# Normalising attention probabilities on GpSimd: one broadcast product over four heads, or four per-head scalar multiplies

### Which function is being tuned?

```python
# x: (8, 512, 128); 16 heads of 64, one shared K and V head; 8 experts, top 2
x = x + 0.5 * moe_ffn(layernorm(x))
x = x + attention(layernorm(x))      # the stage in which the change acts
x = x + 0.5 * moe_ffn(layernorm(x))

def attention(x):
    q = (x @ Wq) per head * 64 ** -0.5;  k, v = split(x @ Wkv)
    sim = q @ k.T + bias             # relative position bias, then a causal mask
    attn = softmax(sim)              # (8, 16, 512, 512)
    return (attn @ v) @ Wout + bout
```

### What does the change do?

POOL multiplies each head's block of probabilities with that head's scalar in each partition, in an instruction of its own, so four instructions take the place of one over the four heads. The semaphore that PE waits on counts four for each unit. The instruction is a TENSOR_SCALAR with a pointer to the scalar, where it was a TENSOR_TENSOR with a broadcast second operand. The schedule's costs are not touched, so the order of tasks on each engine is the same.

```diff
-        NORM, BOUT = counted("pool", ("N",)), counted("pool", ("BO",))
+        NORM, BOUT = counted("pool", ("N",), HG), counted("pool", ("BO",))
...
                         gp.wait_ge(rsum_done, RSUM["R", b, n])
-                        pv = prob[n % 8][:]
-                        g.tensor_tensor(out=pv, in0=pv, in1=rsum[:, n % 8, :].unsqueeze(2).to_broadcast([P, HG, (n % QT + 1) * P]),
-                                        op=ALU.mult).then_inc(norm_done, 1)
+                        for h in range(HG):
+                            pv = prob[n % 8][:, h, :]
+                            g.tensor_scalar(pv, pv, rsum[:, n % 8, h:h + 1], None, ALU.mult).then_inc(norm_done, 1)
```

### What does the profiler show before the change?

The page is one execution under the profiler, slowest core; times in us unless marked ns, Lnnn a source line. Parts: engine busy times, 40 slices in busy tenths (PEclk is TensorE's granted clock), DMA queues, the critical chain, the costliest instruction groups (busy, mean ns, idle before and its releaser), DMA issues.

```text
span 1186.5 us, 24013 instructions
## 1 busy us (share of the span) xinstructions
PE 966.5 (81%) x7158; PEld 810.5 (68%) x7158; DVE 792.2 (67%) x2693; ACT 661.9 (56%) x1714; POOL 603.7 (51%) x450
## 2 busy tenths in 40 slices
PE   1525999927898999889998989998899981999970
PEld 1524999926666776667876767776676761999970
DVE  4672222238888889998879898788887885233326
ACT  1201333317788788668887778877778862233320
POOL 2143454447778654448544358444467472355543
PEclk9996999977999999999999999999999995899995
DMA  6897788821786774100000000000000001777746
GB/s 203 125 99 253 208 209 212 188 70 35 113 125 102 113 118 69 21 10 28 1 2 1 1 15 24 1 2 1 1 20 20 1 19 29 196 208 207 208 135 198
DMA packets 105947, 106.50 MB, mean 90 GB/s; under 512 B 10034, under 2 KB 77748, under 8 KB 105824
## 3 DMA queue, kind: packets, MB, share of 16 engines
q1 hardware_dynamic: 96720, 86.41, 31.8%
q0 software_dynamic: 9104, 18.57, 7.4%
HBM read 65.22 MB, written 40.24 MB: 89 GB/s over the span
## 4 chain that ended last, share of the span: by engine, by line
PE 55%; DVE 20%; issue 8%; DMA 6%; ACT 6%; POOL 3%; SPq 1%; another core or an unknown queue 1%; DVEq 0%; POOLq 0%; ACTq 0%
PE bank L1358 11%; PE bank L1368 10%; PE bank L1447 8%; PE bank L1431 7%; PE bank L1424 6%; PE bank L1425 4%; PE bank L1454 3%; DVE prob L1248 3%; ACT prob L866 2%; DVE qst L1236 2%; POOL yg L754 2%; DMA yg<-y_dram,pos_row 2%; PE bank L1350 1%; DVE x_sb L1205 1%; ACT pT L873 1%
## 5 line engine op out<-in xcount | busy, mean ns | idle before, releaser
L779 POOL TENSOR_TENSOR prob<-prob,rsum 128x512 f32<-128x512 f32 (+3 forms) x128 | 296.4, 2324 | 260.2 <-DVE rsum L1255 259.5
L866 ACT ACTIVATE prob<-prob,negmax 128x384 f32<-128x384 f32 (+3 forms) x512 | 282.4, 553 | 77.9 <-DVE negmax L1248 76.0
L1248 DVE CUSTOM_DVE_ANT_0 prob<-bank,bias_tab 128x384 f32<-128x384 f32 (+3 forms) x512 | 234.5, 486 | 44.5 <-PE bank L1425 42.2
L824 ACT ACTIVATE hT<-bank 128x512 f32<-128x512 f32 x144 | 86.0, 597 | 256.9 <-PE bank L1358 256.9
L1424 PE MATMUL bank<-kst,qst 128*128 128x256 f32 (+2 forms) x512 | 195.3, 391 | 34.3 <-DVE negmax L1248 19.5
L1431 PE MATMUL bank<-ident,prob 128*128 128x128 f32 x1280 | 188.7, 276 | 3.8 <-POOL prob L779 1.9
L1447 PE MATMUL bank<-pT,vst 128*64 128x256 f32 x1280 | 169.5, 395 | 6.9 <-DVE pT L1261 2.3
L1112 DVE COPY yo<-bank 128x128 f32<-128x128 f32 x144 | 42.0, 292 | 196.1 <-PE bank L1368 179.4
L1431 PEld LDWEIGHTS bank<-ident,prob 128*128 128x128 f32 x1280 | 152.4, 142 | 28.0 <-issue 12.3
L1425 PE MATMUL bank<-kst,qst 128*128 128x256 f32 (+2 forms) x512 | 163.5, 328 | 0.0
L1358 PE MATMUL bank<-xrT,w1t 128*128 128x128 f32 x1152 | 156.0, 279 | 2.9 <-DMA w1t<-L_ffn_fc_w 2.2
(11 more groups left out here) (215 smaller groups left out, 1381.9 us busy)
## 6 DMA issues: line engine op xcount, KB each, us to landing
w1t<-L_ffn_fc_w SPq DMA_DIRECT2D x144, 256.0 KB
slot_dram<-fill SPq DMA_DIRECT2D x15, 975.0 KB
bias_dram<-hg SPq DMA_DIRECT2D x1, 5120.0 KB, 54.7
xr<-slot_dram SPq DMA_DIRECT2D x72, 65.0 KB
y_dram<-yo SPq DMA_DIRECT2D x72, 64.0 KB
bias_tab<-bias_dram SPq DMA_DIRECT2D x1, 4096.0 KB, 13.7
in_tile<-y_dram SPq DMA_DIRECT2D x8, 512.0 KB, 4.9
slot_dram<-fill SPq DMA_DIRECT2D x2, 1040.0 KB
```

Of the source, the lines that this page charges most:

```text
L779: g.tensor_tensor(out=pv, in0=pv, in1=rsum[:, n % 8, :].unsqueeze(2).to_broadcast([P, HG, (n % QT + 1) * P]), op=ALU.mult).then_inc(norm_d ...
L824: a.activation(hT[:, n % 2, :], bank[2 + n % 2][:], ACT.Gelu).then_inc(gelu_done, 1)
L866: a.activation(prob[n % 8][:, h, :], prob[n % 8][:, h, :], ACT.Exp, scale=-1.0, bias=negmax[:, i % 8:i % 8 + 1], accum_out=lsum[:, n % 8, ...
L1248: v.tensor_tensor_reduce(out=prob[n % 8][:, h, :], in0=BANK_OF["S", b, n, h][:, 0:w], in1=bias_tab[:, HG * (n // QT) + h, SEQ - w:SEQ], sc ...
```

### What were the times without the change?

| | |
|---|---|
| median of 3 runs | 1192.65 us (1189.17 to 1194.64) |
| profiled execution, its own time | 1188.2 us |
| its span in the trace | 1186.5 us |
| busy: PE, DVE, ACT, POOL | 966.5, 792.2, 661.9, 603.7 us |
| from 345 to 1000 us: PE, DVE, ACT, POOL busy | 591.5, 555.4, 504.4, 355.9 of 655 us |
| L779 on POOL, 128 instructions | 296.4 us busy, 260.2 us idle before them |
| PE granted clock from 345 to 1000 us | 0.92 to 1.00 |

### What was predicted before the run?

PE and DVE were taken to set attention's pace. Shorter holds would give DVE some 25 us back, a third counted as 8 us: 1192.65 - 8 gives about 1184 us, range 1172 to 1195 us.

### Faster or slower?

Change in run time: +9.6%.

The changed kernel takes 1305.68 us (median of 10 runs, 1300.45 to 1308.73), the kernel before 1191.62 us beside it (10 runs, 1184.39 to 1194.64). The ratio is 1.0957, 95% interval 1.0934 to 1.0981: 114 us slower. The profiled execution took 1299.29 us, its span is 1297.6 us.

A forecast was written before the change was run, and what follows sets the result against it.

The forecast's parts named there:

- The new form costs POOL 2.2 to 3.8 us for a widest unit.: On POOL in attention: four scalar multiplies of 512 columns, with one input stream fewer, take 2.2 to 3.8 us against 3.6.
- the sum, which put nothing for POOL: Whole kernel: 1192.65 us less 8 us for shorter DVE holds gives about 1184 us, with no cost for POOL.
- The bound that did come from rows, 4 x 1.04 = 4.2 us: On POOL: at the product's measured rate, four instructions of 512 columns take 4.2 us in place of 3.6.
- PE waits only 1.9 us for the product, so its speed is hardly on the path, and either length fits the idle time before the products.: PE and POOL in attention: either unit length, 4.2 or 2.2 to 3.8 us, fits POOL's 139.6 us idle before the widest products.
- Small DVE instructions stand still while a product runs; with four short ones they wait for the rest of one, at most about 1 us, and DVE gets 25 us back.: DVE in attention: holds cost an estimated 45 us; waits shrink from up to 3.6 us to about 1, returning some 25 us.
- The rival that POOL would keep DVE out through all four: DVE beside POOL's four instructions: held through all of them, time stays at 1192 us; chance 0.35 for within 0.5%.
- Those holds are worth 8 us of the kernel, a third of what DVE gets back.: Chain of waits in attention: PE work takes up most of what DVE frees, so a third is counted, 8 us.
- The other side: over twice the product's time per column, 1225 us.: POOL's scalar form: widest unit 7 us or more, POOL fills, PE waits, DVE held longer; 1225 us, chance 0.09 for slower.

### Why was the prediction wrong?

The prediction was 1184 us, faster, with a range of 1172 to 1195 us; the kernel takes 1305.7 us, against 1191.6. The main cause is that a TENSOR_SCALAR on POOL takes 2.50 ns a column and 0.29 us fixed, while the product with a broadcast operand takes 1.67 ns and 0.19 us. A unit of four heads of 512 columns so takes 6.2 us instead of 3.6, and the static order asks for it before it is done: PE's transposes waited 120.7 us for POOL where they had waited 1.9. With the order of tasks rebuilt for the slower units that wait was 1.0 us, and the same scalar multiplies took 1200.8 us against 1189.4.

- *The new form costs POOL 2.2 to 3.8 us for a widest unit.* This step failed, and with it the sum, which put nothing for POOL. It was an estimate from the idea that one input stream fewer must be faster; no row of the kernel before had this instruction. Measured are 6.2 us. The bound that did come from rows, 4 x 1.04 = 4.2 us at the product's rate, holds for the product alone: four products of one head took 4.0 us and that kernel 1185.9 us. The scalar multiply alone, in one instruction over four heads, took 1274.2 us against 1189.4, so the operation makes the larger part of the loss by itself, though these 85 us hold longer holds on DVE too. The split pays the fixed cost four times a unit; with the old operation that cost no time.
- The Trainium skill, "GPSIMD Engine Reference", section 3.1, gives about 1.8 cycles an element as the best case of an elementwise loop at 1.2 GHz, 769 ns for 512 elements, and about 2.6 for a tensor_tensor, by which 512 elements would take 1109 ns (an estimate). Measured here are 1567 ns for 512 columns of the scalar form and 1044 ns for the product with a broadcast operand, so the product comes out faster than the page has it and the one-input form twice its best case; the measurement decides.
- *PE waits only 1.9 us for the product, so its speed is hardly on the path, and either length fits the idle time before the products.* This failed too. The 1.9 us hold for units of 3.6 us, and still for 4.0 (7.1 us), but with one scalar multiply of 5.4 us PE waited 55.8 us. POOL had 260 us idle before its products and the change added 251 us of work, and yet 114 us were lost. Idle time in sum is no slack for one unit: POOL can't start before the reciprocal and PE won't go past the transposes. With the scheduler told of the true lengths and the scores led further ahead, the same instructions took 1200.8 us, POOL busy 852.5 us, and PE waited 1.0 us for it. The same order on the kernel before took 1233.5 us against 1184.4, so it isn't a better order in itself; why it is 4% worse there is open.
- *Small DVE instructions stand still while a product runs; with four short ones they wait for the rest of one, at most about 1 us, and DVE gets 25 us back.* The hold was read rightly. DVE's busy time fell from 792.2 to 759.0 us, 33 us, in the changed kernel; a layer norm step on 8 columns (L934) fell from a mean of 2.33 us to 0.16, the scaling L1147 from 615 to 490 ns. With one scalar instruction over four heads the long holds were back and DVE was busy 816.8 us. But that shortness bounds the hold failed for the product: with four products of at most 1.04 us DVE's busy time fell by only 10 us, and a DVE instruction on two columns took 4.52 us, to the end of all four. The rival that POOL would keep DVE out through all four so came true there at times, and that kernel took 1185.9 us.
- The Trainium skill, "SBUF — State Buffer", section "SBUF: two separate sides", calls VectorE's second port pair, shared with GpSimd, "an exclusive lock, not a bandwidth split". The trace of the kernel before agrees for the product: two DVE instructions that began during one ended 0.03 and 0.08 us behind its end. For the scalar form the trace agrees only in part: with one scalar instruction of 5.44 us over four heads, a DVE instruction that it held took 3.39 us and ended 1.65 us before that scalar instruction did.
- *Those holds are worth 8 us of the kernel, a third of what DVE gets back.* In the changed kernel the new wait covers it, so this can't be read there. Four products in place of one took 10 us off DVE's busy time and 0.33% off the kernel (0.19 to 0.46%), about 4 us; that is near a third, but no run shows that the 4 us come from DVE.
- *The other side: over twice the product's time per column, 1225 us.* The right kind of cause, too weakly weighted and mis-sized: 1.5 times the time per column with four fixed costs was enough for 1305.7 us, because in this order a widest unit of 4.0 us cost nothing and the kernel with one of 5.4 us already lost 85 us. DVE was not held longer, as that rival had it, but 33 us less.

### What carries over to other kernels?

On POOL an instruction with fewer inputs isn't therefore faster: look for a duration of that very form, and where there is none, give the slow case a real chance. In a kernel with a static order the slack of a task is the time until its consumer comes up for it, not the engine's idle time in sum; when a task's length changes, give the scheduler the new length before judging the change. Where POOL and DVE work side by side, look at what POOL's instructions hold on DVE: splitting the scalar instruction in four took DVE from 816.8 to 759.0 us busy, splitting the product only from 792.2 to 782.0, so shorter POOL instructions don't free DVE by themselves.

### What did the runs show of the hardware?

- TENSOR_SCALAR on POOL, f32 and in place: 2.50 ns a column over 128 partitions with a pointer scalar and 2.51 with a constant, 0.29 and 0.21 us fixed. TENSOR_TENSOR with a broadcast second operand: 1.67 ns and 0.19 us. An addition of two full operands of 512 columns (L741) took 1.26 us, where the broadcast product took 1.04.
- A DVE instruction can be held through more than one POOL instruction: L918 on four columns took 8.85 us through three products in a row, and with four products for one, L919 on two columns took 4.52 us through four. Both had begun before the first product, while POOL ran an indirect DMA instruction (L771).
- Some POOL instructions of the scalar form let DVE pass. In the changed kernel 13 of the 32 L1147 ran wholly inside one multiply, and 7 of them took 0.33 to 0.35 us, undisturbed; in the kernel before 9 of the 32 began inside a product, and none of them ended before it. Why the scalar form holds DVE at one time and not at another is open.

One such moment in the changed kernel's timeline:
```profile
721.22 2.47 POOL L780 TENSOR_SCALAR prob<-prob,rsum 128x384 f32<-128x384 f32 x2 [0.28 <-DVE rsum L1255]
721.68 0.34 DVE L1147 TENSOR_SCALAR slot<-x_sb,mean,rstd 128x128 f32<-128x128 f32 x1
```
